# Low keys of both heads in two row halves, one-row matmuls for the maxima, and one maximum unit a pair in halves

### Which function is being tuned?

```python
kv_rope = kv_c * cos + rotate_half(kv_c) * sin        # 1601 x 64, shared by the 16 heads
q_r  = einsum(q_big, W_qr)                            # 16 heads x 256 queries x 64
k_r  = einsum(kv_rope, W_kr)                          # 16 heads x 1601 x 64
attn = softmax(q_r @ k_r^T)                           # over 1601 keys
ctx  = attn @ kv_rope                                 # then w_kc_kv and Wo
```

### What does the change do?

K2 becomes 128 rows high and holds the low keys twice. The queries of both heads are evicted once more, head 0 in rows 0 to 63 and head 1 in rows 64 to 127 (QX), so that the low-key matmul of each head contracts over 64 rows of its own half. The negative maxima leave QM: the transposed block is copied whole into nmR, and four matmuls with one row each (rows 0, 32, 64, 96) add them for the two tiles and two heads of a pair. The reduction of the maxima is written twice to fill the four rows. A pair now issues the low keys of both tiles, the four one-row matmuls, then the high keys of each tile. Of the maximum units of a pair the first (and the fourth, where there are four) uses QX and K1 in row halves with high parts alone; the others go on with QA's 128 rows. The table places units anew: at most three a pair in groups 1 and 2, and four in three pairs of group 3. The units of group 0, ahead of the loop, are in row halves too.

```diff

 START = [NK * g // 2 for g in range(NG)]
 LAST = [(NK * g + NK - 1) // 2 + 1 for g in range(NG)]
-UNIT_PAIR = [p for p, n in enumerate((4, 4, 3, 3, 2)) for _ in range(n)]
+UNIT_PAIR = [[START[_g] + p for p, n in enumerate(counts) for _ in range(n)]
+             for _g, counts in enumerate(((3, 3, 3, 3, 3, 1), (0, 3, 3, 3, 3, 3, 1), (0, 4, 4, 4, 3, 1)))]
 SIDE = {}


...
     if _g:
         at_pair(START[_g], ("qp", _g + 1))
     for _n in range(2 * NU):
-        at_pair(START[_g] + 1 + UNIT_PAIR[_n], ("u", _g + 1, _n // 2, _n % 2))
+        at_pair(UNIT_PAIR[_g][_n], ("u", _g + 1, _n // 2, _n % 2))
     at_pair(START[_g + 1] - 1, ("nm", _g + 1))
 for _g in range(NG - 1):
-    at_pair(START[_g + 1] + 5 if _g < NG - 2 else LAST[_g] + 1, ("sum", _g))
+    at_pair(START[_g + 2] - 1 if _g < NG - 2 else LAST[_g] + 1, ("sum", _g))
 at_pair(2, ("x2T", 1))
 for _p, _m in ((3, 0), (4, 1), (13, 2)):
     at_pair(_p, ("tot", _m))
...
 for _p in SIDE:

     _u = [_x for _x in SIDE[_p] if _x[0] == "u"]
-    SIDE[_p] = _u[:2] + [_x for _x in SIDE[_p] if _x[0] not in ("u", "nm")] + _u[2:] + [_x for _x in SIDE[_p] if _x[0] == "nm"]
+    SIDE[_p] = _u + [_x for _x in SIDE[_p] if _x[0] not in ("u", "nm")] + [_x for _x in SIDE[_p] if _x[0] == "nm"]


 WEIGHT_ABS = {1: 0, 2: 1, 12: 2}
...

 ring_use("nm", 0)
 for _p in range(NPAIR):
+    _u = [_x for _x in SIDE.get(_p, ()) if _x[0] == "u"]
+    if len(_u) > 3:
+        SIDE[_p] = [_u[0], _u[3], _u[1], _u[2]] + SIDE[_p][4:]
     for _item in SIDE.get(_p, ()):
         for _x in uses_of(_item):
             ring_use(*_x)
...


         ident, identb = sb("ident", [P, P]), sb("identb", [P, P], BF16)
-        ones = sb("ones", [P, P])
+        ones_r = sb("ones", [P, P], F32R)
+        ones = ones_r[:, :].bitcast(F32)
         masks = sb("masks", [P, 2, P], BF16)
         own = sb("own", [P, 2, HP])
         negp = sb("negp", [P, 1])
...
         kv_in, cos, sin = (rope_room[:, NK * DC * i:NK * DC * (i + 1)].rearrange("p (t d) -> p t d", t=NK) for i in range(3))
         kv = sb("kv", [P, NK, 2 * DC])
         K1 = sb("K1", [P, L], F32R)
-        K2 = sb("K2", [DC + 1, L], F32R)
+        K2 = sb("K2", [P, L], F32R)


         x_in, x1, xn, xn2 = (sb(n, [P, TT, DM]) for n in ("x_in", "x1", "xn", "xn2"))
...


         QA = [sb(f"QA{i}", [P, 2, QC], F32R) for i in range(2)]
-        QM = [sb(f"QM{i}", [DC + 1, 2, QC], F32R) for i in range(2)]
+        QX = [sb(f"QX{i}", [P, QC], F32R) for i in range(2)]
+        nmR = [sb(f"nmR{i}", [P, QC], F32R) for i in range(2)]
         probs = fold_room[:, 0:RING * 1024].rearrange("p (r n) -> p r n", r=RING)
         acc_pool = [fold_room[:, 6144 + 1024 * i:7168 + 1024 * i] for i in range(2)]
         acc_dve = [fold_room[:, 8192 + 1024 * i:9216 + 1024 * i] for i in range(2)]
...
         rope_mul, rope_done, kv_dup = sem("rope_mul"), sem("rope_done"), sem("kv_dup")
         f_full, f_free, k_high = ([sem(f"{name}{n}") for n in range(6)] for name in ("f_full", "f_free", "k_high"))
         x1_done = sem("x1_done")
-        q_high = sem("q_high")
+        q_high, q_both = sem("q_high"), sem("q_both")
         nm_done = sem("nm_done")
         sc_full, p_ready, pv_done, pv_out = sem("sc_full"), sem("p_ready"), sem("pv_done"), sem("pv_out")
         add_pool, add_dve = sem("add_pool"), sem("add_dve")
...
             pool.memset(own[:, 1, HD:HP], 1.0).then_inc(const2, 1)
             pool.memset(vs[:, :, :, :], 0.0).then_inc(const2, 1)
             pool.wait_ge(const2, 5)
-            pool.memset(K2[DC:DC + 1, :].bitcast(F32), 1.0).then_inc(const2, 1)
-            pool.wait_ge(const2, 6)
             pool.wait_ge(rope_done, 1)
             pool.tensor_copy(kv[:, :, DC:2 * DC], kv[:, :, 0:DC]).then_inc(kv_dup, 1)
             rstd("b0")
...
                 wait_full(act, "K", c)
                 evac(K1[:, cols], bank("K", c)[:, 0:cols.stop - cols.start]).then_inc(k_high[c], 1)

-            def query_high(g):
+            def query_both(g):

                 wait_full(act, "qp", g)
                 if g >= 2:
                     act.wait_ge(sc_full, NK * (g - 1))
+                evac(QX[g % 2][:, :], bank("qp", g)).then_inc(q_both, 1)
+
+            def query_high(g):
                 for s in range(2):
                     evac(QA[g % 2][0:DC, s, :], bank("qp", g)[s * DC:(s + 1) * DC, :]).then_inc(q_high, 1)
-
-            def query_copy(g):
-                act.wait_ge(q_high, 2 * g + 2)
-                evac(QM[g % 2][0:DC, :, :], QA[g % 2][0:DC, :, :].bitcast(F32))

             def shift_rows(g):
                 wait_full(act, "nm", g)
                 if g >= 2:
                     act.wait_ge(sc_full, NK * (g - 1))
-                for s in range(2):
-                    ins = evac(QM[g % 2][DC:DC + 1, s, :], bank("nm", g)[64 + 32 * s:65 + 32 * s, :])
-                ins.then_inc(free[BANK["nm", g]], 1)
+                evac(nmR[g % 2][:, :], bank("nm", g)).then_inc(free[BANK["nm", g]], 1)

             def context_out(g):
                 act.wait_ge(pv_done, NK * (g + 1))
...
             evac_use(M[:, 0, 0:512], bank("M", 0), "M", 0)
             evac_use(M[:, 1, 0:512], bank("M", 1), "M", 1)
             evac_use(MT[:, 4:6, :], bank("MT", 2).rearrange("p (l d) -> p l d", l=2), "MT", 2)
+            query_both(0)
             query_high(0)
-            query_copy(0)
             exps(4, 0)
             exps(4, 1)
             evac_use(M[:, 1, 512:1024], bank("M", 3), "M", 3)
             evac_use(N[:, 2:4, :], bank("N", 1).rearrange("p (l o) -> p l o", l=2), "N", 1)
             evac_use(N[:, 4:6, :], bank("N", 2).rearrange("p (l o) -> p l o", l=2), "N", 2)
+            query_both(1)
             query_high(1)
-            query_copy(1)
             exps(5, 0)
             exps(5, 1)
             evac_use(N[:, 6:8, :], bank("N", 3).rearrange("p (l o) -> p l o", l=2), "N", 3)
...
                     if item[0] == "x2T":
                         evac_use(*halves(x2T[:, :, own_cols(1)], "x2T", 1))
                     if item[0] == "qp":
+                        query_both(item[1])
                         query_high(item[1])
-                        query_copy(item[1])
                     if item[0] == "nm":
                         shift_rows(item[1])
                     if item[0] == "xT":
...
             def key_low(c):
                 cols = slice(4 * P * c, min(4 * P * (c + 1), L))
                 dve.wait_ge(k_high[c], 1)
-                dve.tensor_tensor(K2[0:DC, cols], bank("K", c)[0:DC, 0:cols.stop - cols.start], K1[0:DC, cols].bitcast(F32),
+                dve.tensor_tensor(K2[:, cols], bank("K", c)[:, 0:cols.stop - cols.start], K1[:, cols].bitcast(F32),
                                   ALU.subtract).then_inc(free[BANK["K", c]], 1)

             def residual(tt):
...
                 dve.tensor_tensor(x1[:, tt, :], bank("op", tt)[:, 0:DM], x_in[:, tt, :], ALU.add).then_inc(free[BANK["op", tt]], 1)

             def query_low(g):
+                dve.wait_ge(q_both, g + 1)
                 for s in range(2):
                     dve.wait_ge(q_high, 2 * g + s + 1)
                     ins = dve.tensor_tensor(QA[g % 2][DC:P, s, :], bank("qp", g)[s * DC:(s + 1) * DC, :], QA[g % 2][0:DC, s, :].bitcast(F32), ALU.subtract)
...
                 else:
                     wait_full(dve, "nmT", 1)
                 cols = nmW[:, :, :].rearrange("p b (j r) -> p j b r", r=32)
-                dve.tensor_reduce(cols[:, 2:4, :, 0], pmax[:, :, :, :], AX.X, ALU.max, negate=True).then_inc(nm_done, 1)
+                for j in (0, 2):
+                    ins = dve.tensor_reduce(cols[:, j:j + 2, :, 0], pmax[:, :, :, :], AX.X, ALU.max, negate=True)
+                ins.then_inc(nm_done, 1)

             def add(t):

...
                     ins.then_inc(full[BANK["qp", g]], 1)

             def units_ready(g):
-                pe.wait_ge(q_high, 2 * g + 2)
-                if g:
-                    freed(pe, "qp", g)
-                else:
+                pe.wait_ge(q_both, g + 1)
+                if g == 0:
                     for n in range(4):
                         pe.wait_ge(k_high[n], 1)

-            def unit(g, u, c, heads=range(2)):
+            def unit(g, u, c, heads=range(2), rows=DC):

                 blk, cp = divmod(u, 2)
                 if g and u == c == 0:
                     units_ready(g)
+                if rows == P:
+                    freed(pe, "qp", g)
                 ks = CH_AT[2 * cp + c]
-                rows = slice(0, P if g else DC)
                 for s in heads:
-                    name = ("u", g, u, c, s)
+                    name, r = ("u", g, u, c, s), slice(s * DC, (s + 1) * DC)
                     wait_free(pe, *name)
-                    pe.matmul(bank(*name)[:, 0:CH], QA[g % 2][rows, s, blk * P:(blk + 1) * P], K1[rows, ks:ks + CH],
-                              start=True, stop=True).then_inc(full[BANK[name]], 1)
+                    if rows == P:
```

(71 more changed lines are left out.)

### What does the profiler show before the change?

One profiled execution on the slowest core, in us unless ns is written; L12 is line 12 of the kernel. 1 busy time (PEld: TensorE's weight loads), 2 busy tenths in 40 slices (PEclk: granted clock), 3 DMA queues, 4 the chain that ended last, 5 costly groups with the idle time before them and its releaser, 6 DMA issues.

```text
span 253.8 us, 3416 instructions; the slowest of 8 cores (249.2 to 253.8 us)
## 1 busy us (share of the span) xinstructions
PE 228.6 (90%) x1319; PEld 134.9 (53%) x1319; DVE 167.4 (66%) x278; ACT 104.8 (41%) x127; POOL 82.7 (33%) x68
## 2 busy tenths in 40 slices
PE   7959999989998999999999979999999899995424
PEld 7736776746665565656554537555546344433202
DVE  1485447694784678856769894878884373697380
ACT  2004301531424763467444359643431773632321
POOL 3510010000001335574564850833632747300100
PEclk9995999985999999999999999999999999999875
DMA  5999970000007200000004000000000000000000
GB/s 110 304 281 272 349 252 3 4 0 3 0 0 232 101 3 0 0 1 0 3 0 165 3 0 3 0 0 0 0 3 0 0 0 3 0 0 0 21 3 21
DMA packets 3792, 13.55 MB, mean 53 GB/s; under 512 B 576, under 2 KB 1088, under 8 KB 3008
## 3 DMA queue, kind: packets, MB, share of 16 engines
q1 hardware_dynamic: 3776, 13.34, 17.4%
HBM read 13.08 MB, written 0.26 MB: 53 GB/s over the span
## 4 chain that ended last, share of the span: by engine, by line
PE 76%; DVE 11%; issue 4%; DMA 4%; ACT 3%; SPq 1%; POOL 0%; POOLq 0%; DVEq 0%; ACTq 0%
PE psum L1203 18%; PE psum L1171 11%; PE psum L1192 10%; PE psum L1193 8%; DMA rope_room<-in_cos 4%; PE psum L1148 3%; PE psum L1117 2%; PE psum L1215 2%; PE psum L1226 2%; DVE fold_room L764 2%; PE psum L1067 2%; PE psum L1005 2%; PE psum L1094 2%; SPq L336 1%; DVE vs L775 1%
## 5 line engine op out<-in xcount | busy, mean ns | idle before, releaser
L740 DVE TENSOR_REDUCE pmax<-psum 128x1 f32<-128x402 f32 x128 | 66.3, 569 | 18.7 <-PE psum L1171 18.3
L526 ACT ACTIVATE fold_room<-psum 128x1024 f32<-128x1024 f32 (+1 forms) x52 | 52.3, 1024 | 59.7 <-PE psum L1193 57.8
L440 POOL TENSOR_TENSOR fold_room<-fold_room 128x1024 f32<-128x1024 f32 (+1 forms) x19 | 46.0, 2422 | 43.7 <-ACT fold_room L526 43.7
L1203 PE MATMUL psum<-fold_room,kv 128*64 128x512 f32 (+1 forms) x208 | 52.9, 609 | 0.8 <-ACT rope_room L458 0.7
L1192 PE MATMUL psum<-QA,K 128*128 128x512 f32 (+1 forms) x104 | 43.1, 415 | 3.1 <-issue 2.1
L1193 PE MATMUL psum<-QM,K 65*128 65x512 f32 (+1 forms) x104 | 41.0, 394 | 0.0
L1171 PE MATMUL psum<-K,QA 128*128 128x402 f32 (+1 forms) x128 | 36.9, 375 | 0.5 <-DVE pmax L740 0.4
L1171 PEld LDWEIGHTS psum<-K,QA 128*128 128x128 f32 (+1 forms) x128 | 21.8, 188 | 23.1 <-issue 14.3
L1192 PEld LDWEIGHTS psum<-QA,K 128*128 128x128 f32 (+1 forms) x104 | 19.2, 185 | 20.1 <-issue 15.8
L764 DVE TENSOR_TENSOR fold_room<-fold_room 128x1024 f32<-128x1024 f32 x16 | 24.3, 1518 | 0.3
L1203 PEld LDWEIGHTS psum<-fold_room,kv 128*64 128x64 f32 (+1 forms) x208 | 11.9, 135 | 20.0 <-issue 15.9
(11 more groups left out here) (156 smaller groups left out, 276.5 us busy)
## 6 DMA issues: line engine op xcount, KB each, us to landing
fold_room<-in_Wq SPq DMA_DIRECT2D x2, 1024.0 KB, 16.5
WoT<-in_Wo SPq DMA_DIRECT2D x1, 2048.0 KB, 26.5
fold_room<-in_kc_q SPq DMA_DIRECT2D x4, 384.0 KB, 13.0
WoT<-in_w_gate SPq DMA_DIRECT2D x1, 1024.0 KB, 6.6
WoT<-in_w_up SPq DMA_DIRECT2D x1, 1024.0 KB, 8.7
WoT<-in_w_down SPq DMA_DIRECT2D x1, 1024.0 KB, 4.8
fold_room<-in_W_qr SPq DMA_DIRECT2D x4, 192.0 KB, 11.2
kckv<-in_kc_kv SPq DMA_DIRECT2D x1, 512.0 KB, 19.7
```

The costliest lines, as they stand in the source:

```text
L440: pool.tensor_tensor(acc[0:m, :], acc[0:m, :], probs[0:m, slot(t), :], ALU.add).then_inc(add_pool, 1)
L526: act.activation(probs[0:m, slot(t), :].rearrange("p (s n) -> p s n", s=2), psum[0:m, 2 * (t % 2):2 * (t % 2) + 2, :], ACT.Exp).then_inc(p ...
L740: dve.tensor_reduce(pmax[:, s, blk, k:k + 1], bank(*name)[:, 0:CH], AX.X, ALU.max).then_inc(free[BANK[name]], 1)
L1203: ins = pe.matmul(psum[s * DC:(s + 1) * DC, PV, :], kv[0:m, k, 0:DC], probs[0:m, slot(t), s * QC:(s + 1) * QC], start=k == 0, stop=k == NK ...
```

### How long did it take before?

| | before |
|---|---|
| time, median of 3 runs | 256.42 us (255.44 to 257.01) |
| the profiled execution: time, span of its slowest core | 256.03 us, 253.8 us |
| TensorE busy over the span | 228.6 us (90%) |
| VectorE busy | 167.4 us (66%) |
| ScalarE busy | 104.8 us (41%) |
| GpSimd busy | 82.7 us (33%) |
| VectorE maxima of the units (L740) | 66.3 us in 128 instructions |
| chain that ended last, TensorE's share | 76% |

### What was predicted before the run?

The prediction took TensorE to bound the attention loop, with VectorE second. Its terms, 256.4 - 5 (score blocks) - 3.6 (halved units) - 0.5 (units ahead) + 2 (VectorE's order, exponentials), gave about 249.5 us, range 245.5 to 255.0.

### Did it help?

New time over old: 1.0191, so slower.

The kernel became slower: 261.43 us as the median of 4 runs (261.31 to 262.13) against 256.5 us (255.44 to 257.01) before, a ratio of 1.0191 with a 95% interval of 1.0157 to 1.0224. In the profiled executions the slowest core has a span of 259.5 us, where before had 253.8; most of the difference lies in the attention loop.

A forecast was written before the change was run, and what follows sets the result against it.

The forecast's parts named there:

- TensorE bounds the loop: Attention loop, about 80 to 218 us: TensorE busy 22.64 of 24 us with maximum units, 18.00 of 18 in the last group.
- The row halves run side by side: Low keys of a pair: four 64 row matmuls overlap by halves and cost two slots, 0.46 us.
- The score block of a pair falls from 1.84 to 1.65 us: Score matmuls of each pair of tiles in the attention loop: the shorter block saves 5 us over 26 pairs.
- The one-row matmuls cost 0.27 us: Four one-row matmuls of a pair, estimated at 0.27 us from self-attention's eight 32 row records starting within 1.07 us.
- Halved units save 3.6 us: Attention loop: 20 of the 48 maximum units run in halves and save about 0.18 us each, 3.6 us.
- The units ahead of the loop give 0.5 us: The 16 maximum units ahead of the loop are spaced by VectorE's maxima, so only 0.5 us is saved.
- 2 us back for VectorE's order and the exponentials: Attention loop: VectorE near 95% in stretches with units; its order and the closer wait on exponentials cost 2 us.
- The strongest way to the other side: Loop pairs: 64 row halves do not overlap, 26 pairs gain 4 x 0.23 us each, about 280 us; slower by over 1%: 0.10.

### Why was the prediction wrong?

The prediction was 249.5 us with a range of 245.5 to 255.0 us, and the kernel took 261.43 us. The main cause, by the runs, is the price of a change of the array's shape: about 0.20 us on TensorE each time that matmuls of 128 rows, of 64 row halves and of one row follow one another. The new score block saves one slot of 0.23 us and adds two such changes, 0.40 us. A run that only reordered the same matmuls, with three more changes a pair, made a pair without units 0.60 us longer (4.98 to 5.58 us) and the kernel 7.8% slower than before, where the change itself made it 1.9% slower; part of that is a clock that fell in the loop of its slowest core, but on a core that kept its clock the loop was still 12.0 us longer than after.

- *TensorE bounds the loop.* Right in the main. TensorE was busy 229.7 of 259.5 us after, and in pairs without units each variant's time moved by what its score matmuls took; in stretches with units it now also waited 4.0 us for VectorE. The loop of the kernel before ran to 225.5 us, not to about 218 as I read it.
- *The row halves run side by side.* Right. Four 64 row matmuls with 512 columns fill two slots (a slot is the 0.23 us between full matmuls of one shape), and four one-row matmuls one slot. The Trainium skill says in "TensorE: Matmul & The Clock Gate", part 3 on packing small matmuls, that matmuls at different places of the array run concurrently. The trace agrees: the four one-row matmuls of a pair share one entry at 219.46 us with 0.50 us from the first start to the last end.
- *The score block of a pair falls from 1.84 to 1.65 us.* This is the step that failed. It measured 2.14 us after and 1.96 before. Before held 0.11 us for the entry behind the contexts that I left out. After, I priced slots alone: 0.46 us for the low keys, 0.27 for the one-row matmuls, 0.92 for the high keys; they took 0.66, 0.43 and 1.05, each with the price of getting into its shape and, but for the high keys, out of it. The first weight load of a new shape started together with its matmul, where between matmuls of one shape it started 0.22 us ahead. So 26 pairs cost 26 x 0.18 = 4.7 us where I had them save 5. The Trainium skill states in "TensorEngine Tiling (Array Packing)", Key Properties, that changing the tiling mode drains the engine. The trace has a price at each such change, 0.43 us instead of 0.23 us for a block of one slot between two changes; that emptying the array is what costs it is not shown.
- *The one-row matmuls cost 0.27 us.* Mis-sized: their block takes 0.43 us. My yardstick was eight records of 32 row matmuls within 1.07 us in self-attention; scaling it down to a quarter shrank the way into and out of the shape as well, which a short block pays in full. The price stood in that row: its eight records are two blocks of four, the contexts, in the same number format, step 0.43 us, and 1.07 less 2 x 0.43 leaves 0.21 us (an estimate). Without these matmuls, with the maxima not subtracted, the kernel took 253.18 us, 1.2% less than before: the low keys in halves would have paid, their block for the maxima turned the gain into a loss.
- *Halved units save 3.6 us.* In part. Ahead of the low keys a halved unit takes 0.29 us where a full one took 0.37 between the scores and 0.47 or more among the contexts, and a pair with three units in which nothing waits fell from 5.37 to 5.11 us. But TensorE's waits for the maxima went from 0.4 to 4.0 us. With the new units and the old scores the kernel took 259.39 us, 1.0% more than before, with 3.9 us of such waits.
- *The units ahead of the loop give 0.5 us.* Not seen: eight matmuls took 1.97 us from start to the next line's start (60.74 to 62.71), before 1.98 (62.49 to 64.47), though they run in halves now. The first score came at 74.9 to 80.0 us on the eight cores before and at 75.3 to 79.7 after, so 0.5 us cannot be read from there. That VectorE's reductions set the spacing of these units was not tested.
- *2 us back for VectorE's order and the exponentials.* Too little by about 1 us. The waits for a free bank alone took 3.6 us more, but 2.1 us of waits at the first scores of a group went away, and all of TensorE's waits in the loop went from 3.7 to 6.7 us. The nearer wait for exponentials showed when the new scores ran with the old units: 1.1 us at the start of the loop. With all of the change, units fill that place.
- *The strongest way to the other side was halves that do not overlap, 280 us.* The side was the right one to fear, the mechanism was not: they overlap.

How the total comes about: the new scores with the old units took 263.66 us, 2.65% or 6.8 us more than before; the new units beside the new scores took back about 2 us, since shorter pairs gained more than the waits for VectorE cost. In the loop of the whole change, 4.7 us longer, the score blocks cost 26 x 0.18 = 4.7 us and the waits 3.0 us, so units and the rest gave about 3 us back (an estimate, by difference). The prediction's terms add up to 249.3 us, which it gave as about 249.5.

What stays open is what the 0.20 us is made of. The trace shows where it falls: of two pairs of halves at 213.82 and 214.15 us, with the one-row matmuls at 214.48, the first step and the step into the new shape are 0.33 us each, 0.10 more than a slot. No run separates emptying the array from the weight load that comes late.

### What carries over to other kernels?

Count a matmul's array time only between neighbours of one shape, and put a price on every change of shape beside it: here 0.20 us, nearly a slot of 512 columns. Packing into row halves pays when a block saves clearly more than its changes cost (the low keys in halves saved two slots, 0.46 us, for one more change: 4.54 us a pair instead of 4.80), so bring small matmuls of one shape together, and think twice before a block of its own for a single row. A price per matmul from a longer block of packed matmuls is too low for a short block among other shapes. And when TensorE gets shorter beside an engine that is 87% busy, the order of the work decides whether the gain stays.

### What did the runs show of the hardware?

- A block of one slot (0.23 us among its like) took 0.43 us between two changes of row shape, the same for 128 rows, 64 row halves and one row.
- Matmuls of 128 and of 65 rows alternated at 0.23 us a step in the kernel before, with no such price.
- From the contexts, which put out 64 columns of the array, into the 128 column scores of the kernel before, the step out is 0.53 us instead of 0.43 (213.74, 214.17, 214.70 us) and the first score step 0.33 instead of 0.23: a change of the column shape cost about 0.20 us there, half on each side.
- Four one-row matmuls, one slot, and four 64 row matmuls, two slots, cost nearly the same behind the low keys (1.09 and 1.13 us from the low keys to the high keys): nearly half of the one-row block's 0.43 us is its change of shape.
